# Residual additions spread between weight splits, and the first attention scores put ahead of half the query projection

### What is the reference?

```python
h = _layernorm(x) * (1 + ca) + sa                      # layer 0, start of the kernel
Q = (h @ Wq.T).reshape(B, QL, HEADS, HEAD_DIM)
scores = einsum('bqhd,khd->bhqk', Q, K) * SCALE
...
# layer 1, last stage: t is the normalised token, x the residual inside the block
logits = t @ gate_w.T
probs = softmax(logits); topv, topi = top_k(probs, 6)
cw = zeros((T, E)).at[arange(T)[:, None], topi].add(topv / topv.sum(-1, keepdims=True))
g = einsum('td,eid->eti', t, eg_w)
u = einsum('td,eid->eti', t, eu_w)
routed = einsum('eti,edi,te->td', silu(g) * u, ed_w, cw)
shared = silu(t @ sg_w.T) * (t @ su_w.T) @ sd_w.T
out = x + (routed + shared)
x_final = x_layer + gb * out
```

### Which lines change?

At the front, the first queries are picked right behind the second projection piece; the third and fourth pieces are made in two parts each, behind the score chunks 1 to 4; the modulation rows move to later chunks, and chunks 2 to 4 lose their filling. The second half of the queries is put ahead of the high parts of the later pieces on ScalarE. The first keys come with 8 transfers in place of 24. In the last stage, 25 keep-busy products are added ahead of the transposes, 15 are taken out ahead of the first expert tile, and each residual addition stands behind the split of a tile of its own.

```diff
--- before.py
+++ after.py
@@ -417,8 +417,8 @@
         for piece in range(self.nch):
             for n in range(2):
                 part = self.k_dram[0:HD, n * self.per_strip + piece * 512:n * self.per_strip + (piece + 1) * 512]
-                for row in range(STRIP * n, STRIP * n + MROW, HD):
-                    sp.dma_start(self.k_in[row:row + HD, piece * 512:(piece + 1) * 512], part).then_inc(self.k_first[piece], 16)
+                sp.dma_start(self.k_in[STRIP * n:STRIP * n + MROW, piece * 512:(piece + 1) * 512],
+                             part.unsqueeze(0).broadcast_to([MROW // HD, HD, 512])).then_inc(self.k_first[piece], 16)
 
     def keys_split(self, eng, h):
         eng.wait_ge(self.k_split, 2 * (h + self.nch))
@@ -438,7 +438,7 @@
 
         for piece in range(self.nch):
             cols = slice(piece * 512, (piece + 1) * 512)
-            pool.wait_ge(self.k_first[piece], 96)
+            pool.wait_ge(self.k_first[piece], 32)
             pool.tensor_tensor(self.k_rows[:, 0, cols], self.k_in[:, cols], self.zeros[:, 0:1].broadcast_to([P, 512]),
                                ALU.add).then_inc(self.k_high, 1)
             pool.wait_ge(self.k_high, piece + 1)
@@ -843,11 +843,10 @@
             if front is None:
                 projection.products(pe)
             else:
-                for n in range(4):
-                    if n == 3:
-                        pick_queries(0, 2)
-                    front.tokens_ready(pe, n % 2)
+                for n in range(2):
+                    front.tokens_ready(pe, n)
                     projection.product(pe, n)
+                pick_queries(0, 2)
             values_ahead = min(2, projection.tiles)
             for t in range(values_ahead):
                 projection.value_products(pe, t)
@@ -863,6 +862,8 @@
                     projection.value_products(pe, t)
                 if front is not None and n == 0:
                     pick_queries(1, 4)
+                if front is not None and 1 <= n <= 4:
+                    projection.half_product(pe, 2 + (n - 1) // 2, (n - 1) % 2)
                 if front is not None:
                     front.later_products(pe, n, projection, self.q_first)
                 if n == steps + 2:
@@ -971,8 +972,8 @@
             if raw:
                 projection.high_parts(act, 0)
                 put_first_queries(0, 2)
+                put_first_queries(1, 4)
                 projection.high_and_whole(act)
-                put_first_queries(1, 4)
                 load_table()
                 front.take_later(act)
             else:
@@ -1017,7 +1018,7 @@
 
     COL_BANK = 6
 
-    ROWS = ((3, 0, 2, 5), (4, 0, 5, 5), (6, 0, 3, 7), (7, 0, 4, 7), (10, 1, 0, 6), (11, 1, 1, 6), (13, 1, 2, 4), (14, 1, 5, 4), (16, 1, 3, 7), (17, 1, 4, 7))
+    ROWS = ((6, 0, 2, 5), (7, 0, 5, 5), (8, 0, 3, 7), (9, 0, 4, 7), (11, 1, 0, 6), (12, 1, 1, 6), (13, 1, 2, 4), (14, 1, 5, 4), (16, 1, 3, 7), (17, 1, 4, 7))
 
     def __init__(self, room, psum, space, ident, ident_bf, mod_col, mod_row, gates, x, h_t, wq):
         self.psum, self.ident, self.ident_bf, self.mod_col, self.mod_row, self.gates = psum, ident, ident_bf, mod_col, mod_row, gates
@@ -1069,7 +1070,7 @@
             attention.load_first_k(sp)
             attention.load_v(sp, 0)
             for piece in attention.k_first:
-                sp.wait_ge(piece, 96)
+                sp.wait_ge(piece, 32)
             sp.dma_start(self.wmod[:, 0, :, first:6 * D], by_row[0][:, :, first:6 * D]).then_inc(self.w_loaded[1], 16)
             sp.wait_ge(self.w_loaded[1], 16)
             sp.dma_start(self.wmod[:, 1, :, :], by_row[1]).then_inc(self.w_loaded[2], 16)
@@ -1211,7 +1212,7 @@
             mm.then_inc(self.later_full, 1)
 
     def filling(self, n):
-        return 0 if n in self.at_chunk else 6
+        return 0 if n in self.at_chunk or n <= 4 else 6
 
 
 
@@ -1383,6 +1384,13 @@
             mm = pe.matmul(self.psum[:, 4 + n % 4, :], self.w[:, k, i, c * P:(c + 1) * P],
                            self.h_t[:, k, half * 512:(half + 1) * 512], start=(k == 0), stop=(k == DC - 1))
         mm.then_inc(self.full, 1)
+
+    def half_product(self, pe, n, k):
+        i, c, half = self.pieces[n]
+        mm = pe.matmul(self.psum[:, 4 + n % 4, :], self.w[:, k, i, c * P:(c + 1) * P], self.h_t[:, k, half * 512:(half + 1) * 512],
+                       start=(k == 0), stop=(k == DC - 1))
+        if k == DC - 1:
+            mm.then_inc(self.full, 1)
 
     def products(self, pe):
         for n in range(len(self.pieces)):
@@ -2366,7 +2374,7 @@
                     mm = pe.transpose(psum[0:n_exp, 5 + 2 * (t // 4), (t % 4) * P:(t % 4 + 1) * P], e[:, t, :], ident[:, :])
                 mm.then_inc(cw_turned, 1)
 
-            keep_busy(pe, psum, ident_bf, 20, 0)
+            keep_busy(pe, psum, ident_bf, 45, 0)
             for t in range(TT):
                 if t % 2 == 0:
                     pe.wait_ge(even_ready, t // 2 + 1)
@@ -2384,7 +2392,6 @@
                         mm = pe.matmul(psum[:, 3, t * n_exp:(t + 1) * n_exp], h_t[:, k, t * P:(t + 1) * P], w_router[:, k, :],
                                        start=(k == 0), stop=(k == DC - 1))
             mm.then_inc(s_full, 1)
-            keep_busy(pe, psum, ident_bf, 15, 0)
             walk(pe, position, {2: turn_weights})
             def turn_results(half):
                 pe.wait_ge(y_taken, DC * (half + 1))
@@ -2486,8 +2493,9 @@
             pool.wait_ge(even_ready, TT // 2)
             pool.wait_ge(odd_ready, TT // 2)
             for i in range(TT // 2):
+                split(0, 3 + i)
                 residual(i)
-            with pool.Fori(1, (UT - 1) // 2) as it:
+            with pool.Fori(1 + TT // 4, (UT - 1) // 2) as it:
                 split(it, 1)
                 split(it, 2)
```

### What did one profiled run look like?

How to read it: one execution, slowest core, us unless ns; L and a number is a source line. 1 busy time by engine, 2 the same in 40 slices (tenths; PEclk the granted TensorE clock), 3 DMA queues, 4 the chain that set the end, 5 groups by cost and what they waited for, 6 DMA issues and landing times. The chain is left out here.

```text
span 1770.3 us, 33610 instructions
## 1 busy us (share of the span) xinstructions
PE 1702.0 (96%) x12511; PEld 1045.2 (59%) x12514; DVE 1392.2 (79%) x1930; ACT 1152.1 (65%) x2279; POOL 525.8 (30%) x549
## 2 busy tenths in 40 slices
PE   9999999999999999889999989999999999889998
PEld 6433333333333333655444478888888888768886
DVE  7999999999999995368999667777767777646665
ACT  3788888888888887556888455555545454533333
POOL 7555334344444412011334201211121010142221
PEclk9999999999999999899999999999999999889999
DMA  6322222223322300113546010000000000034332
GB/s 168 55 53 47 57 51 46 46 46 73 69 53 58 71 20 10 37 31 67 134 121 168 29 33 16 24 9 15 23 9 23 15 12 1 19 93 116 104 104 77
DMA packets 50689, 97.48 MB, mean 55 GB/s; under 512 B 11673, under 2 KB 22009, under 8 KB 49131
## 3 DMA queue, kind: packets, MB, share of 16 engines
q1 hardware_dynamic: 50379, 95.58, 22.6%
q10 hardware_dynamic: 192, 0.30, 0.1%
HBM read 64.58 MB, written 15.92 MB: 45 GB/s over the span
## 5 line engine op out<-in xcount | busy, mean ns | idle before, releaser
L1002 ACT ACTIVATE a_probs<-psum 128x512 f32<-128x512 f32 x1280 | 693.3, 597 | 121.9 <-PE psum L770 91.6
L900 DVE TENSOR_REDUCE a_max_part<-psum 128x1 f32<-128x1024 f32 x512 | 621.1, 1223 | 35.9 <-PE psum L706 34.0
L770 PE MATMUL psum<-a_q_max,a_k_rows 51*128 51x512 f32 x1280 | 409.3, 465 | 0.8 <-ACT a_probs L1002 0.7
L749 PE MATMUL psum<-a_probs,a_v_ext 128*32 128x256 f32 (+1 forms) x4600 | 395.1, 415 | 7.0 <-issue 6.9
L706 PE MATMUL psum<-a_k_rows,a_q_rows 48*128 48x512 f32 x1280 | 352.8, 427 | 0.9 <-DVE a_max_part L900 0.9
L770 PEld LDWEIGHTS psum<-a_q_max,a_k_rows 51*128 51x128 f32 x1280 | 167.0, 184 | 270.2 <-ACT a_probs L1002 215.1
L749 PEld LDWEIGHTS psum<-a_probs,a_v_ext 128*32 128x32 f32 x4600 | 91.3, 107 | 206.5 <-issue 105.6
L706 PEld LDWEIGHTS psum<-a_k_rows,a_q_rows 48*128 48x128 f32 x1280 | 151.8, 186 | 13.1 <-issue 3.8
L895 DVE TENSOR_REDUCE a_neg_max<-psum 128x1 f32<-128x1024 f32 x128 | 150.8, 1219 | 8.3 <-PE psum L706 7.9
L2352 PE MATMUL psum<-high_t_parts,high_gu 128*128 128x512 f32 x600 | 150.5, 401 | 6.9 <-POOL high_gu L2470 6.9
L624 POOL TENSOR_TENSOR a_max_bf<-a_neg_max,a_zeros 128x8 bf16<-128x8 f32 x64 | 14.7, 230 | 426.9 <-issue 390.2
(11 more groups left out here) (280 smaller groups left out, 2164.0 us busy)
## 6 DMA issues: line engine op xcount, KB each, us to landing
o<-a_o_out SPq DMA_DIRECT2D x56, 256.0 KB, 2.2
a_k_in<-in_k SPq DMA_DIRECT2D x90, 128.0 KB, 4.6
a_q_rows<-q_high SPq DMA_DIRECT2D x122, 64.0 KB, 2.4
gu_in<-in_w_gu SPq DMA_DIRECT2D x25, 256.0 KB, 2.8
high_cw<-cw SPq DMA_DIRECT2D x22, 256.0 KB, 4.0
a_v_in<-in_v SPq DMA_DIRECT2D x16, 256.0 KB, 5.8
a_o<-o SPq DMA_DIRECT2D x8, 512.0 KB, 4.6
wide_qk_in<-in_wqk SPq DMA_DIRECT2D x16, 256.0 KB, 2.7
```

The costliest lines, as they stand in the source:

```text
L749: mm = pe.matmul(psum[32 * g:32 * g + 32, 7, cols], self.v_ext[:, b, block_at, :], self.probs[:, j % self.pring, cols], start=(j < 4 and f ...
L770: pe.matmul(psum[:, self.bank_of(self.filling(j)), :], k_rows[rows, b, k0:k0 + P], self.q_max[rows, u % 2, :], start=True, stop=True).then ...
L900: dve.tensor_reduce(self.max_part[:, u % 2, qt, ch:ch + 1], psum[:, 2 * (n % 2):2 * (n % 2) + 2, :], AX.XY, ALU.max).then_inc(self.s1_free, 1)
L1002: act.activation(self.probs[:, p % self.pring, :], psum[:, self.bank_of(self.filling(j)), :], ACT.Exp).then_inc(self.exp_done, 1)
```

### How long did it take before?

| | before |
|---|---|
| median of 3 runs | 1769.31 us |
| profiled execution, its own time | 1772.17 us |
| its span in the profile | 1770.3 us |
| TensorE products busy | 1702.0 us (96%) |
| VectorE busy | 1392.2 us (79%) |
| ScalarE busy | 1152.1 us (65%) |
| GpSimd busy | 525.8 us (30%) |
| granted TensorE clock, mean | 0.987 |

### Did it help?

Run time stayed within half a per cent, down by 0.32%.

The changed kernel took 1763.01 us in the median of eight runs (1760.44 to 1766.98), the kernel before 1769.15 us (1767.24 to 1775.3). The ratio is 0.9968, 95% interval 0.9958 to 0.9979: about 6 us faster, where 10 us had been forecast.

A forecast was written before the change was run, and what follows sets the result against it. The prediction took both changed places to be bounded by TensorE's order of work. It summed 1769.3 - 9.4 (last-stage stall) + 0.6 (keep-busy products) - 1.2 (front) = 1759.3 us, stated as 1759.2 us, range 1755.0 to 1763.5.

The forecast's parts named there:

- The main cause: Last stage, fourth expert tile: subtraction put ahead of the residual additions saves 6.87 us idle and slow products, 9.4 us.
- The prediction's way to the other side: Last stage: spread additions make four tiles wait some 3 us, clock falls (2.6 us each), near 1778 us; slower chance 0.03.
- The keep-busy products: Last stage: 25 more cost 1.4 to 2.9 us, partly paid back; 15 taken out beside VectorE's ranking; net 0.6 us lost.
- The front: Kernel start: first scores near 20 instead of 22.59, mostly given back between chunks; three fillings fewer leave 1.2 us gained.
- Faster by over 0.5%: Whole kernel: chance 0.68 of this outcome, against 0.29 for within 0.5% and 0.03 for slower by over 0.5%.

### Why was the prediction right, and where it was off?

**The main cause, as forecast.** The four residual additions stood in GpSimd's program ahead of the fourth expert tile's subtraction, and TensorE waited for it. Spreading them behind the splits, and nothing else, took the median from 1768.43 to 1760.0 us, 8.4 us less; the ratio of 0.9941 (0.9918 to 0.9964) is 10 us, with 4 us either way. The forecast for this part was 9.4 us: 6.87 us of idle time and 2.6 us of products at the lower clock behind it. In the traces the two positions around the stall took 18.07 us before and 8.35 us with the additions spread, 9.7 us less. With the additions left in place, two further kernels still showed the stall: 7.50 us of idle time and twelve products in 5.49 us with the front changed, 7.49 us and 5.00 us with the keep-busy products changed. The prediction's way to the other side was that each of four tiles would wait some 3 us for its spread addition and lose 2.6 us to the clock. That didn't come: a position stays at 4.17 us. Its 1778 us isn't the sum of its terms either, as four times 5.6 us on top of 1759 us is about 1781 us.

**The keep-busy products: 0.6 us lost, forecast.** Changed alone they gave a ratio of 1.0007 (0.9996 to 1.0018), 1.2 us slower with 2 us either way. Sign and size agree, but no difference is not ruled out. The price depends on the clock that they meet. Where it was at full, the time from the start of the last stage to the third position's products was 15.2 us with the old numbers of products and 16.5 to 16.6 us with the new ones, 1.4 us lost. Where it was at 0.50, it was 19.2 us with the old and 19.0 us with the new. The 45 products themselves took 2.67 us in the one case and 4.96 us in the other.

**The front: 1.2 us gained, forecast; none that can be measured.** The picking of the queries behind the second projection piece, the later pieces in halves and the 8 key transfers together gave a ratio of 0.9998 (0.9987 to 1.0009), that is -0.4 us with 2 us either way. The 1.2 us are not ruled out by this. The prediction gave no working for them beyond three fillings fewer, at 0.5 us each.

The traces say more. The first projection piece starts between 13.7 and 15.7 us from one profile to the next, so the landmarks are counted from it. The first scores come 7.9 us behind it in all four profiles with the old front, and 5.05 us in the three with the new one: 2.8 us earlier. The first whole maxima come 28.4 us behind it with the old front and 27.5 us with the new one, where the clock holds (14.71 to 43.09, 14.56 to 42.02): 0.9 us are left. At the last sums of the first attention it is 710.9 us (711.7 in one) against 709.7 and 709.8 us, about 1.1 us gained. So up to there the step was right, and a little too large. Behind it the head start is lost in code that nobody changed: the small experts' stage, from these sums to the first ones of the second attention, took 97.7 to 99.2 us in the four profiles with the new front (one of them with the wait for ScalarE filled) and 93.5 to 97.2 us in the four with the old one. Why isn't shown, and with one profile for each timing it may be chance.

```profile
L960 ACT ACTIVATE a_o_out<-psum x32: 598/607/607, 71.3 to 724.4; 128x512 f32<-128x512 f32 x32
L915 DVE COPY a_o_out<-psum x32: 673/692/692, 822.1 to 1003.3; 128x512 f32<-128x512 f32 x32
...
L960 ACT ACTIVATE a_o_out<-psum x32: 597/606/606, 76.1 to 729.9; 128x512 f32<-128x512 f32 x32
```

(the tile view of the attentions' sums, shortest, median and longest in ns, then first and last start: two lines of the changed kernel with the clock up at the front, then one of its profile in which it fell). Where the clock fell, the last sums begin at 729.9 us, 5.5 us later than in the other profile of the same code.

**What the sum left out: the clock at the front.** It took the new order there at the full clock only, and let TensorE's half-empty stretch at 18.3 to 19.8 us, where it waits 0.75 us for ScalarE, cost nothing. In one profiled execution of the changed kernel the clock stood at 0.50 from about 21 to 31 us, half pieces took 2.07 us in place of 1.13 us, and the first whole maxima came 26.5 us after the first reduction began (20.32 to 46.81), against 21.9 us in a second timing of the same code (20.14 to 42.02): 4.6 us lost. In the Trainium skill, TensorE: Matmul & The Clock Gate, section "Terms", the penalty is about the time at the lower clock times the share of pulses held back; an estimate from that page is 10 x 0.5 = 5 us, and the trace's 4.6 us agree with it. That the thin stretch brings the fall is only argued: the same stretch was there in all three profiles with the new front and its wait, and one of them had the fall. None of the four with the old front had it, nor did the one in which 12 keep-busy products filled the wait.

**Why the first timing gave 6 us and not 10.** The three parts, each changed alone, multiply to 0.9946 (0.9941, 1.0007 and 0.9998). The second timing of the whole change gave 0.9948 (0.9928 to 0.9968), 9 us faster than before. The first timing, with 0.9968 (0.9958 to 0.9979), lies apart from both, though the intervals overlap. The mean granted clock was 0.987 to 0.991 in its eight executions and 0.993 in four of the six of the second. Time goes with the clock execution by execution: the four at 0.993 took 1758.11 to 1759.05 us, those at 0.987 to 0.989 1762.51 to 1766.98 us. Much of the spread lies in code that nobody changed: the small experts' stage alone took from 93.5 to 99.2 us in the eight profiles. Between the two profiles of the changed kernel, the one with the fall at the front is 4.8 us behind at the whole maxima and 6.9 us behind at the start of the last stage, then 2.4 us better to the third position, where its clock was up: 4.4 us in all, the difference of the spans. How often the clock falls at the front isn't known, since only one execution of each timing left a trace; whether the first timing's missing 4 us are that fall or the luck of the stages behind is left open.

**The chances.** Faster by over 0.5% was given 0.68. The first timing, 0.32%, says no, the second, 0.52%, says yes; the true gain stands near that bound, and the range of 1755.0 to 1763.5 us held both medians.

### What carries over to other kernels?

An engine that runs its program in order delays whatever stands behind a block of work that nobody needs yet: look for the releaser of the largest idle gap, and put what is needed at the end between the pieces that are needed now, one at a time. The pieces and the block between them must fit into the period of what they feed: here the rest of a split, an addition and the next subtraction took 5.6 us (1570.82 to 1576.44), and the period is 8.35 us. Count the waits in that, too. GpSimd had sat idle for 5.23 us until ScalarE gave it the high part of the down weights, so the addition began late, and the subtraction ended only 0.3 us ahead of TensorE's start. The idle gap's price is the wait plus the slow products behind it. A reordering that opens a thin stretch on TensorE early in a chain should be priced at both clocks, and a gain of 1 or 2 us in a kernel whose executions differ by 6 us by clock can't be read from the median of a few runs. Landmarks in the traces, counted from a common start, show it where it arises, but not that it lasts to the end.

### What did the runs show of the hardware?

VectorE and GpSimd held each other up when both read two tensors from SBUF. Timeline of the changed kernel:

```profile
1580.90 1.29 POOL L2489 TENSOR_TENSOR x<-x 128x512 f32<-128x512 f32 x1
...
1581.07 1.66 DVE L2515 TENSOR_TENSOR high_hid<-high_prod,high_cw 128x512 f32<-128x512 f32 x1
...
1582.14 1.75 POOL L2477 TENSOR_TENSOR high_gu<-gu_in,high_gu 128x512 fp32r<-128x512 f32 x1
```

VectorE's product takes 0.69 us in the median of its 46 instances and 1.66 us here; it ends at 1582.73, 0.54 us after GpSimd's addition ended at 1582.19. GpSimd's subtraction, started at 1582.14, takes 1.75 us in place of 1.29 us. That reads as if each ran only when the other had finished its instruction. The Trainium skill, SBUF — State Buffer, section "Who interferes with whom", says that a VectorE instruction with two SBUF inputs contends with a GpSimd instruction that reads SBUF, and calls the hold on the shared port pair an exclusive lock. The trace agrees, with these 1.66 us and 1.75 us. It cost nothing here, as TensorE kept its 4.17 us.

The clock's falls come at other places from one execution to the next of the same code: at the front in one of the changed kernel's two profiles (0.50 at 21 to 31 us) and not in the other, at the start of the last stage the other way round. The Trainium skill, TensorE: Matmul & The Clock Gate, section "What's actually happening", says that the activity monitor runs free of the kernel, so that one kernel shows different numbers of slow products from run to run, depending on how it stands at the kernel's start. These two profiles agree in that one code met the lower clock at different places.
